# Gathering one tile in 32 row by row on SyncE's and ScalarE's queues in two summing stages of a graph network

**Profile.** One profiled execution on the slowest core, in us unless ns is written; L12 is line 12 of the kernel. 1 busy time (PEld: TensorE's weight loads), 2 busy tenths in 40 slices (PEclk: granted clock), 3 DMA queues, 4 the chain that ended last, 5 costly groups with the idle time before them and its releaser, 6 DMA issues. The chain is left out here.

```text
span 6623.4 us, 105007 instructions
## 1 busy us (share of the span) xinstructions
PE 4222.5 (64%) x19699; PEld 2996.7 (45%) x19699; DVE 4367.4 (66%) x14710; ACT 3074.2 (46%) x8088; POOL 4597.4 (69%) x4727
## 2 busy tenths in 40 slices
PE   7888333399910058840028887997998887666665
PEld 2444100077710046630015555776776776444443
DVE  9999566599944433334348886665665776677776
ACT  0788100066610035520018886554665666555555
POOL 0577677577767767767766665776776776777775
PEclk7999655599955579975569999998999999888787
DMA  0000366599956677766668887998998998445544
GB/s 5 2 2 2 111 202 202 177 246 256 257 194 205 208 234 251 253 204 209 205 214 308 312 306 262 320 318 282 319 317 252 307 312 282 137 154 160 162 155 136
DMA packets 398460, 1397.47 MB, mean 211 GB/s; under 512 B 113530, under 2 KB 173249, under 8 KB 291720
## 3 DMA queue, kind: packets, MB, share of 16 engines
q1 hardware_dynamic: 184616, 936.43, 39.4%
q0 software_dynamic: 213728, 459.79, 25.7%
HBM read 884.03 MB, written 570.66 MB: 220 GB/s over the span
## 5 line engine op out<-in xcount | busy, mean ns | idle before, releaser
L1235 ACT ACTIVATE gcn_n_hT<-gcn_n_hT_ps 128x256 f32<-128x256 f32 x784 | 300.1, 383 | 1404.9 <-PE gcn_n_hT_ps L1173 1403.7
L149 POOL DMA_INDIRECT gcn_e_rows<-z,gcn_e_index x784 | 756.7, 965 | 281.3 <-issue 224.2
L155 POOL DMA_INDIRECT gcn_n_A<-runs,gcn_n_index x720 | 736.4, 1023 | 282.6 <-issue 200.1
L899 PE MATMUL hop_e_out_ps<-w_hop,hop_e_hT 128*128 128x260 f32 x3136 | 836.3, 390 | 0.0
L1186 PE MATMUL gcn_n_out_ps<-w_gcn,gcn_n_hT 128*128 128x256 f32 x3136 | 813.0, 382 | 0.0
L743 DVE SCALAR_TENSOR_TENSOR gcn_e_run<-gcn_e_run,gcn_e_flag,gcn_e_rows 128x256 f32<-128x256 f32 x784 | 382.0, 487 | 594.4 <-DMA gcn_e_rows<-z,gcn_e_index 574.6
L781 PE MATMUL gcn_e_carry<-gcn_e_run,dst_fix 128*128 128x256 f32 x4 | 2.4, 715 | 1020.8 <-DVE gcn_e_run L743 1020.8
L600 POOL DMA_INDIRECT sorted_src<-src_rec_now,src_pos_now x392 | 378.2, 965 | 331.9 <-DVE src_pos_now L467 221.3
L1282 DVE SCALAR_TENSOR_TENSOR gcn_n_h<-gcn_n_A,gcn_n_factor,gcn_n_X 128x256 f32<-128x256 f32 x784 | 358.5, 479 | 356.9 <-DMA gcn_n_A<-runs,gcn_n_index 321.8
L899 PEld LDWEIGHTS hop_e_out_ps<-w_hop,hop_e_hT 128*128 128x128 f32 x3136 | 540.6, 192 | 67.5 <-ACT hop_e_hT L931 11.1
L1186 PEld LDWEIGHTS gcn_n_out_ps<-w_gcn,gcn_n_hT 128*128 128x128 f32 x3136 | 539.0, 192 | 41.9
(11 more groups left out here) (338 smaller groups left out, 12397.6 us busy)
## 6 DMA issues: line engine op xcount, KB each, us to landing
runs<-gcn_e_run SPq DMA_DIRECT2D x98, 1024.0 KB
gcn_n_X<-z SPq DMA_DIRECT2D x98, 1024.0 KB
x<-gcn_n_O SPq DMA_DIRECT2D x49, 1040.0 KB
hop<-hop_e_made SPq DMA_DIRECT2D x49, 1040.0 KB
hop_e_first_made<-hop SPq DMA_DIRECT2D x49, 1040.0 KB
hops<-hop_e_made SPq DMA_DIRECT2D x49, 1040.0 KB
hop_n_X<-x SPq DMA_DIRECT2D x49, 1040.0 KB
runs<-gin_e_run SPq DMA_DIRECT2D x49, 1024.0 KB, 4.2
```

Of the source, the lines that this page charges most:

```text
L149: return e.indirect_dma_start(out=out, out_offset=None, in_=table, in_offset=bass.IndirectOffsetOnAxis(ap=index, axis=0))
L155: return e.indirect_dma_start(out=out, out_offset=None, in_=table, in_offset=bass.IndirectOffsetOnAxis(ap=index, axis=0), bounds_check=row ...
L899: last = e.matmul(out_ps[o][:, 0:WIDE], hT[t % RINGS][:, k, :], weight[:, k, :], start=(k == 0), stop=(k == KC - 1))
L1235: e.activation(hT[o][:, :, :], hT_ps[o][:, 0:KC, :], ACT.Copy).then_inc(copied, 1)
```

**Old kernel.**

| what | value |
|---|---|
| time, median of 3 (lowest to highest) | 6623.97 us (6621.54 to 6624.39) |
| profiled execution, its time / its span | 6625.22 us / 6623.4 us |
| busy PE / DVE / ACT / POOL, share of the span | 64% / 66% / 46% / 69% |
| gathers of the two gcn summing stages | 784, 756.7 us busy |
| first and last gather of the two stages | 1856.4 us, 3404.0 us |

**Computes.**

```python
def gcn_conv(x, W, src, dst, n):
    h = x @ W
    ones = jnp.ones(src.shape[0], dtype=h.dtype)
    deg = jax.ops.segment_sum(ones, dst, num_segments=n)
    dinv = jnp.where(deg > 0, jax.lax.rsqrt(deg), 0.0)
    norm = dinv[src] * dinv[dst]
    msgs = h[src] * norm[:, None]
    return jax.ops.segment_sum(msgs, dst, num_segments=n)
# in the layer, with self loops added to src and dst:
h = gcn_conv(x, W1, src, dst, n)
h = jax.nn.relu(h)
return gcn_conv(h, W2, src, dst, n)
```

**Patch.** Inside the loop (not in the four groups ahead of it, nor in the last), and only in the two gcn stages, the last tile of the fourth group of a turn is no longer gathered by GpSimd. SyncE's and ScalarE's queues each fetch 64 of its 128 rows, one transfer a row: the row number is loaded from the table in SBUF into a register, eight loads ahead of the eight transfers that use them. The 64 rows are spread over the first three groups of the turn; SyncE does its share ahead of the wait for the group's store. VectorE waits for all 128 rows on a semaphore of their own before it adds that tile. ScalarE had no work in this function before.

```diff
+        by_row, LOAD = sem("by_row"), 8
+
+        def single(g, b, t):
+            return not beside and not first(g) and b == R - 1 and t == G - 1
+
+        def rows_by_hand(e, g, b, half):
+            n_rows = P // 2
+            cut = [n_rows * k // (R - 1) for k in range(R)]
+            lo, hi = half * n_rows + cut[b], half * n_rows + cut[b + 1]
+            for k in range(lo, hi, LOAD):
+                at = [(p, e.value_load(tabs["other"][p:p + 1, bass.ds((g - b) * G + (R * G - 1), 1)], min_val=0,
+                                       max_val=s.NP - 1)) for p in range(k, min(k + LOAD, hi))]
+                for p, row in at:
+                    e.dma_start(rows[R - 1][p:p + 1, G - 1, :], table[bass.ds(row, 1), :]).then_inc(by_row, 16)
+
...
                     for t in range(G):
+                        if single(g, b, t):
+                            continue
                         gather(e, rows[b][:, t, :], table[:, :], index[b][:, t:t + 1]).then_inc(got[b][t // Q], 16)
...
                     if not first(g):
-                        wait_free(e, got, g, b)
+                        for q in range(G // Q):
+                            if single(g, b, q * Q + Q - 1):
+                                e.wait_ge(got[b][q], (g - b) * (16 // R) + 16)
+                            else:
+                                e.wait_ge(got[b][q], (g - b) * (16 * Q // R))
...
                     for t in range(G):
-                        wait_rows(e, got, g, b, t)
+                        if t % Q == 0 and single(g, b, t + Q - 1):
+                            e.wait_ge(got[b][t // Q], (g - b) * (16 // R) + 16 * Q)
+                        else:
+                            wait_rows(e, got, g, b, t)
+                        if single(g, b, t):
+                            e.wait_ge(by_row, (g - b) * (16 * P // R))
...
+            if not beside:
+                @block.scalar
+                def _(e):
+                    def body(g, b):
+                        if not isinstance(g, int) and b < R - 1:
+                            if b == 0:
+                                e.wait_ge(summed, g * G)
+                            rows_by_hand(e, g, b, 1)
+
+                    run_groups(e, s, body)
+
             @block.sync
             def _(e):
...
                 def body(g, b):
+                    if not first(g) and not isinstance(g, int) and b < R - 1 and not beside:
+                        rows_by_hand(e, g, b, 0)
                     e.wait_ge(summed, (g + 1) * G)
                     e.dma_start(tile_rows(view, g), run[b][:, :, :]).then_inc(put[b], 16)
```

**Predicted.** GpSimd's gather issue was taken to bound each gcn summing stage. With the hand-issued rows hidden, 6624 - 28 = 6596, less hidden edges, gave 6598 us, range 6590 to 6830 us; faster 0.47, same 0.12, slower 0.41.

**Effect.** Run time went up by 13.2%.

| kernel | time (lowest to highest) | ratio, 95% interval |
|---|---|---|
| before, same chip | 6622.76 us (6619.69 to 6624.39) | |
| after | 7494.58 us (7488.60 to 7505.44) | 1.1319 (1.1299 to 1.1338) |

The change costs 872 us. Over 22 turns of the loop that is 872 / 22 = 39.6 us a turn: a turn of 41 us now takes 80.6 us. From store to store the traces have 40.6 to 40.8 us a turn before, and 81.1 to 81.6 us after.

The account below looks back on a forecast made before the run.

Parts of the forecast that it names:

- That GpSimd's gathers pace the summing stages, and that each one taken away is worth 1.26 us: Both gcn summing stages: GpSimd's gather issue sets the pace; one gather fewer in each of 22 turns saves 28 us, 0.4%.
- The issue of a transfer, 0.25 us plus 0.05 us: SyncE's and ScalarE's queues: issuing a one-row transfer costs 0.25 us plus 0.05 us to the next, from the nearest one-partition issues.
- That 0.28 us would do for the load and the arithmetic: On each queue, 0.58 us a row less 0.30 us for issue leaves 0.28 us for register load and address arithmetic.
- That a queue has 37 us for its rows: Each queue's turn of about 41 us, less landing 3.2 us and one sum 0.49 us, leaves 37 us for 64 rows.
- The landing: Per turn, time allowed for the one-row transfers to arrive before VectorE's sum: 3.2 us.
- The strongest way to the other side: On the queues a row costs 0.7 us: turn 48.5 us, 22 turns add 165 us, about 6790 us; slower overall 0.41.
- The smaller rival: One-row transfers crowd few DMA engines and delay the gathers' landings; should cost little, priced in the range, no chance of its own.

**Why the prediction was wrong.**

The main cause: on each of two queues a row handled one by one took about 0.73 us to load its number into a register and another 0.43 us to issue its one-row transfer (1.16 us on SyncE, 1.13 us on ScalarE), one row after the other. SyncE's 64 rows take 74 us of a turn that GpSimd's gathers fill in 41 us, so SyncE's queue sets the pace and a turn takes 81 us. A second, smaller part is a pause of 3.8 us on SyncE behind the branch to the next turn, 0.1 us in the kernel before: over 20 places it is about 73 of the 872 us.

Three measurements show it. With all transfers kept but one load for each block of 21 or 22 rows, the kernel took 6590.2 us, against 6615.3 for the kernel before. With half of the rows left out it took 6671.6 us. With the loads alone, and every tile gathered by GpSimd again, it took 6802.1 us. Whatever took work off the queues took loss away, most of all the loads, and the small transfers kept without them cost nothing.

- **That GpSimd's gathers pace the summing stages, and that each one taken away is worth 1.26 us.** Right. With only 16 rows a queue, hidden behind the gathers, the kernel took 28.7 us less than before (ratio 0.9954, 0.9937 to 0.9970), against the forecast's 22 x 1.26 = 28 us. With one load for a block it took 25.1 us less.
- **The issue of a transfer, 0.25 us plus 0.05 us.** Near: 0.225 us for the transfer, 0.28 us to the next instruction, and 0.43 us with the address arithmetic ahead of it. The forecast put that arithmetic in with the load.
- **That 0.28 us would do for the load and the arithmetic, since eight loads taken together may overlap.** This is the step that failed. No row of the kernel before had a register load, and the number was what had to be left over for the change to pay, not a measurement. Measured, load and arithmetic took 1.16 - 0.28 = 0.88 us. The median load takes 0.27 us by itself; the address ahead of it, the register work (0.15 us) and the bounds assertion behind it, the gaps, and some loads of up to 1.4 us make it 0.73 us, and the transfer's address arithmetic is the other 0.15 us. Eight loads in a row took 5.5 us and did not overlap: in the trace each is followed by its own register work and assertion before the next begins. A block's first load took 0.45 us (median) and the later ones 0.27 us, so blocks may save something on the first; loads outside blocks were not tried. The Trainium skill, page "DMA: Bandwidth & Descriptors", section "Latency and other measured facts", has a floor of about 600 ns for a `tensor_load`, which the compiler amortises by unrolling four times. The trace's median of 272 ns on SyncE and 283 ns on ScalarE is below that floor; with the instructions around each load, 0.73 us in blocks of eight, it is above. Worked out from the page's figure, an estimate: 64 x 0.6 = 38 us a turn for the loads alone. The trace has 47 us.
- **That a queue has 37 us for its rows, all but landing and one sum.** Too generous. By the trace the rest of the turn is about 7.3 us and not 3.7: four stores of 0.65 us, 0.9 us of waiting for VectorE's last sum, and the pause of 3.8 us, which the forecast had not. The landing was smaller than its 3.2 us, as VectorE started 1.3 us after the last transfer was issued. With 32 rows a queue the rows took 40.0 us of a turn of about 44 us and the kernel was 0.8% slower (ratio 1.0084, 1.0067 to 1.0101); with 16 they were hidden. From the kernel with 32 rows, an estimate: at (41 - 4) / 1.25, about 30 rows a queue, the change costs nothing and gains nothing.
- **The strongest way to the other side, 0.7 us a row and 6790 us.** The right mechanism in the main, far too small: 1.16 us a row in place of 0.7, and 39.6 us more a turn in place of 7.5. The pause behind the branch it did not have. Past the break-even point each further 0.1 us on a row costs 22 x 64 x 0.1 = 141 us, so the time is very steep in a term that nothing measured had priced, and both the chance of slower and the range's upper end were too small.
- **The smaller rival, one-row transfers that crowd the DMA engines and delay the gathers.** Not seen. With all transfers kept and the loads gone the loss vanished, and after the change the DMA engines were busy 33% of the stage against 62% before.

There is a second cost in the same instructions, which the forecast had not: SyncE also stores the results. With 64 loads a turn and no transfers, VectorE waited 232.9 us between 1900 and 2400 us for stores that stood behind loads. In the kernel after the change the list of VectorE's waits has no stores; the longer wait for the rows comes first.

**What to carry to other kernels.**

Price work per row on a sequencer by all instructions that a row needs, loads, register arithmetic and assertions included, and compare rows times that price with the time of the bulk instruction it replaces. Measure the price at the number of rows that you mean to use: here it was 1.16 us with 64 rows a turn, 1.25 with 32 and 1.37 with 16, as the slow loads stay and the fast ones go. In the full change 128 rows at 1.16 us on two queues stood against one gather of 1.26 us. If no row of the profile has the price, compute how steep the time is beyond the break-even point, and let the range say so. A queue that also issues stores delays them by whatever is put ahead of them. Look between the turns of a lengthened loop too: the pause behind its branch can grow, here from 0.1 to 3.8 us.

**What the runs showed of the hardware.**

- A bounds-checked load of a row number from SBUF into a register: median 272 ns on SyncE and 283 ns on ScalarE for the load alone, up to 1422 ns; 0.73 us a row on SyncE with its address, register work and assertion. Long ones come behind a 1 MB store among others: with the loads alone, SyncE's second and third load behind each store took 971 and 930 ns (median), most later ones 272 ns. ScalarE, which issues no store, had long ones too. What makes them long was not tried.
- A one-row transfer of 1 KB with its row in a register: 225 ns on SyncE's queue, 213 ns on ScalarE's; with its address arithmetic about 0.4 us apart.
- With 64 rows a queue in the loop, SyncE paused for 3.65 to 3.83 us behind the branch to the next turn and ScalarE for 2.35 to 2.67 us. With the row numbers' loads reduced to one a block, with the loads alone, or with 32 or 16 rows, SyncE's pause was 0.20 to 0.27 us. The packets of instructions on DMA queue q14 rose in the same way: 79 before, 323 with the full change, and with half of the rows a turn:

```profile
q14 instruction: 85, 0.70, 0.0%
```

This looks as if the longer loop body's code were fetched again in each turn and SyncE waited for it; that reading is argued, not tested. The pause itself is in the trace, and what it grew by, 20 x (3.77 - 0.12) = 73 us, is about a twelfth of the loss.
